# A histogram of clipped graph edges: 64 high by 64 low digits in two column groups, in place of 32 by 128 in four

**Trace summary.** One profiled execution on the slowest core, in us unless ns is written; L12 is line 12 of the kernel. 1 busy time (PEld: TensorE's weight loads), 2 busy tenths in 40 slices (PEclk: granted clock), 3 DMA queues, 4 the chain that ended last, 5 costly groups with the idle time before them and its releaser, 6 DMA issues. The chain is left out here.

```text
span 923.0 us, 12523 instructions
## 1 busy us (share of the span) xinstructions
PE 602.1 (65%) x4227; PEld 365.6 (40%) x4227; DVE 573.3 (62%) x1280; ACT 271.6 (29%) x520; POOL 332.8 (36%) x384
## 2 busy tenths in 40 slices
PE   6336689568788583066643556624948854989996
PEld 5214456345565372032221212214936533733432
DVE  6976999999975773875564455456342438393222
ACT  1033223212224230233131131321043434445553
POOL 6023222123334124577773777700031201023333
PEclk9997555655879655565555655555556975599999
DMA  6000000000000005011121111100000000000000
GB/s 184 2 1 1 1 1 1 1 1 1 1 1 2 2 0 82 6 36 23 36 36 18 22 23 37 9 1 0 1 1 1 1 0 1 0 1 12 11 11 11
DMA packets 26729, 13.42 MB, mean 15 GB/s; under 512 B 20436, under 2 KB 23861, under 8 KB 26423
## 3 DMA queue, kind: packets, MB, share of 16 engines
q1 hardware_dynamic: 21430, 11.08, 4.6%
q0 software_dynamic: 5248, 1.68, 2.6%
HBM read 11.19 MB, written 1.55 MB: 14 GB/s over the span
## 5 line engine op out<-in xcount | busy, mean ns | idle before, releaser
L1405 POOL DMA_INDIRECT edge_src_row<-src_rows_dram,slot_src_index x160 | 173.2, 1082 | 57.4 <-issue 48.0
L582 POOL TENSOR_TENSOR wa_scores<-wa_scores,wa_max 128x512 f32<-128x512 f32 x32 | 37.1, 1159 | 161.4 <-DVE wa_max L763 161.4
L480 POOL TENSOR_TENSOR ln_xs<-xn,ln_stats 128x256 f32<-128x256 f32 x32 | 21.3, 675 | 155.6 <-DVE ln_stats L453 138.0
L627 PE MATMUL wa_s_ps<-wa_kbd,wa_qk 64*64 64x512 f32 x128 | 55.3, 954 | 29.2 <-issue 29.1
L1820 PE MATMUL moe_h_ps<-xT,moe_w 128*128 (+1 forms) x128 | 63.2, 630 | 1.7 <-ACTq L1902 1.7
L526 PE MATMUL ln_pT<-ident,ln_xs 128*64 128x128 f32 x128 | 30.8, 411 | 50.1 <-POOL ln_xs L480 49.3
L1917 DVE SCALAR_TENSOR_TENSOR moe_weighted<-moe_y_ps,moe_b_cols,moe_G 128x512 f32<-128x512 f32 x32 | 22.5, 746 | 61.1 <-ACT moe_G L1899 60.7
L1519 PE MATMUL moe_h_ps<-xT,moe_w 65*128 65x512 f32 x64 | 57.1, 1043 | 0.0
L1247 DVE TENSOR_TENSOR edge_e<-edge_src_row,edge_dst_row 128x40 f32<-128x40 f32 x16 | 3.2, 200 | 77.1 <-DMA edge_src_row<-src_rows_dram,slot_src_index 77.0
L720 ACT ACTIVATE wa_probsT<-wa_t_ps 128x512 f32<-128x512 f32 x32 | 19.1, 597 | 103.8 <-PE wa_t_ps L635 103.8
L113 DVE TENSOR_TENSOR edge_scratch<-edge_scratch,last_dst_lo 128x3072 bf16<-128x3072 bf16 x28 | 49.0, 1749 | 0.0
(11 more groups left out here) (376 smaller groups left out, 1457.1 us busy)
## 6 DMA issues: line engine op xcount, KB each, us to landing
edge_onehot_T<-slot_lo_dram SPq DMA_DIRECT2D x16, 320.0 KB
edge_src_row<-src_rows_dram,slot_src_index POOLq DMA_INDIRECT x160, 2.6
edge_scratch<-in_L_ffn_edge_index SPq DMA_DIRECT2D x2, 1024.0 KB, 6.2
xrow<-in_x SPq DMA_DIRECT2D x4, 256.0 KB, 7.7
out_h<-h SPq DMA_DIRECT2D x4, 256.0 KB, 2.6
moe_w<-in_L_ffn_W SPq DMA_DIRECT2D x2, 256.0 KB
src_rows_dram<-src_rows SPq DMA_DIRECT2D x1, 320.0 KB
moe_w<-in_L_ffn_W SPq DMA_DIRECT2D x2, 128.0 KB
```

The costliest lines, as they stand in the source:

```text
L582: pool.tensor_tensor(sc[b][:], sc[b][:], bc(mx[b][:], WIN), ALU.subtract).then_inc(shifted, 1)
L627: ins = pe.matmul(s_ps[b][half], qk[b][half, 0, :], kbd[b][half])
L1405: pool.indirect_dma_start(gs[b][:, j, :], None, srow_dram, bass.IndirectOffsetOnAxis(edges.src_index[:, x:x + 1], axis=0))\
```

**Old kernel.**

| what | value |
|---|---|
| median of 3 runs | 923.88 us (923.68 to 924.94) |
| the profiled execution's own time | 924.83 us |
| its span, first to last instruction | 923.0 us |
| PE busy | 602.1 us, 65% |
| DVE busy | 573.3 us, 62% |
| POOL busy | 332.8 us, 36% |
| ACT busy | 271.6 us, 29% |

**Computes.**

```python
def _forward(x, edge_index, W_gat, att_src, att_dst, b_gat, ...):
    h = (x_flat @ W_gat).reshape(M, HEADS, NUM_EXPERTS)
    src = jnp.concatenate([edge_index[0], loops])
    dst = jnp.concatenate([edge_index[1], loops])
    e = jax.nn.leaky_relu(a_src[src] + a_dst[dst], negative_slope=0.2)
    e_max = jax.ops.segment_max(e, dst, num_segments=M)
    ee = jnp.exp(e - e_max[dst])
    denom = jax.ops.segment_sum(ee, dst, num_segments=M)
    msg = h[src] * (ee / (denom[dst] + 1e-16))[:, :, None]
    agg = jax.ops.segment_sum(msg, dst, num_segments=M)...
    scores = _layernorm(agg, ln_gamma, ln_beta).reshape(M, HEADS, NUM_EXPERTS).mean(1)
    ...                                  # top two of four experts, their outputs weighted
```

**Change tried.** Both digits now have 64 values: the high digit is the node shifted right by 6, the low one its last 6 bits. `clo` and `chi` both have 64 rows per column and lie side by side in the room that `clo` had alone. A product has 64 stationary and 64 moving columns and goes in turn to two groups of 64 output partitions. At the end `count_acc` is 64 columns wide; two products with every other column of `fold` put even and odd high digits into the two halves of the output partitions, in place of one with `fold4`, which is gone together with the instruction that made it.

```diff
-        self.after(dve, dve.tensor_scalar(digit, node, 7, None, ALU.arith_shift_right))
+        self.after(dve, dve.tensor_scalar(digit, node, 6, None, ALU.arith_shift_right))
...
-        self.after(dve, dve.tensor_scalar(digit, node, P - 1, None, ALU.bitwise_and))
+        self.after(dve, dve.tensor_scalar(digit, node, D - 1, None, ALU.bitwise_and))
...
-            dve.tensor_tensor(k.fold4[:], k.fold[:, 0:TILES], k.fold[:, TILES:D], ALU.add)
...
-    wide, narrow = P * CCH, TILES * CCH
-    clo = [room[:, b * wide:(b + 1) * wide].rearrange("p (c q x) -> p c q x", c=CCH // 2, x=2) for b in range(2)]
+    wide, half = P * CCH, D * CCH
+    clo = [room[:, b * wide:b * wide + half].rearrange("p (c q x) -> p c q x", c=CCH // 2, x=2) for b in range(2)]
+    chi = [room[:, b * wide + half:(b + 1) * wide].rearrange("p (c q x) -> p c q x", c=CCH // 2, x=2)
+           for b in range(2)]
...
-    count_acc, count_sum = acc[:, 0, HALF:HALF + P], acc[:, 1, HALF:HALF + TILES]
-    grouped = left.rearrange("p c v -> p (c v)")[:, 0:P]
+    count_acc, count_sum = acc[:, 0, HALF:HALF + D], acc[:, 1, HALF:HALF + TILES]
+    grouped = left.rearrange("p c v -> p (c v)")[:, 0:D]
...
-                    g = j % 4 * TILES
-                    ins = pe.matmul(count_acc[g:g + TILES], chi[q][:, j // 2, :, j % 2], clo[q][:, j // 2, :, j % 2], start=False, stop=False,
+                    g = j % 2 * D
+                    ins = pe.matmul(count_acc[g:g + D], chi[q][:, j // 2, :, j % 2], clo[q][:, j // 2, :, j % 2], start=False, stop=False,
                                     skip_group_check=True)
...
-            pe.matmul(count_sum, grouped, k.fold4[:], start=False, stop=False, skip_group_check=True)
+            for x in range(2):
+                pe.matmul(count_sum[x * D:(x + 1) * D], grouped, k.fold[:, x::2], start=False, stop=False,
+                          skip_group_check=True)
```

More of the change, by code:

```diff
@@ L197, in allocate_constants @@
     k.b2_0 = mem.sb("moe0_b2_cols", [P, E0 // 2])
-    k.fold4 = mem.sb("fold_quarters", [P, TILES])
     k.wl1 = mem.sb("attn1_w", [P, 4, D])
@@ L1183, in graph_router @@
     room = edges.scratch[:, 0:3 * EC].bitcast(BF16)
-    wide, narrow = P * CCH, TILES * CCH
-    clo = [room[:, b * wide:(b + 1) * wide].rearrange("p (c q x) -> p c q x", c=CCH // 2, x=2) for b in range(2)]
+    wide, half = P * CCH, D * CCH
+    clo = [room[:, b * wide:b * wide + half].rearrange("p (c q x) -> p c q x", c=CCH // 2, x=2) for b in range(2)]
+    chi = [room[:, b * wide + half:(b + 1) * wide].rearrange("p (c q x) -> p c q x", c=CCH // 2, x=2)
+           for b in range(2)]
     room = room[:, 3 * wide:]
-    chi = [room[:, b * narrow:(b + 1) * narrow].rearrange("p (c q x) -> p c q x", c=CCH // 2, x=2) for b in range(2)]
-    iota_twice = room[:, 2 * narrow:2 * narrow + 2 * P].rearrange("p (q x) -> p q x", x=2)
+    iota_twice = room[:, 0:2 * P].rearrange("p (q x) -> p q x", x=2)
     lo_row = [loop.sb(f"edge_onehot_T{b}", [P, RCH * P], BF16) for b in range(2)]
@@ L1195, in graph_router @@
     xval = loop.sb("more_values", [P, GX, GH, GE + 1])
-    room = room[:, 3 * narrow:].bitcast(F32)
+    room = room[:, 2 * P:].bitcast(F32)
     xolo = room[:, 0:GX * P].rearrange("p (c q) -> p c q", c=GX)
```

**Outcome.** Change in run time: -0.89%.

The changed kernel takes **917.17 us** (median of 4 runs, 914.52 to 917.41), the kernel before beside it 924.41 us (4 runs, 923.68 to 926.84): a ratio of 0.9911, with an interval of 0.9884 to 0.9937 (estimated from all the runs; the quotient of the two medians is 0.9922). The forecast was 918.0 us, with a range from 916.0 to 921.2. The profiled execution of the changed kernel is its fastest, 914.52 us with a span of 912.7.

The account below looks back on a forecast made before the run. POOL's gathers, some held up by DVE's comparisons, were taken to bound the loop. Gathers -5.16, chunk 8 -0.80, loop end +0.2 and first stage -0.1 sum to -5.9 us: median 918.0 us, range 916.0 to 921.2.

Parts of the forecast that it names:

- The hold of a gather: POOL's gathers: one beginning inside a DVE comparison loses the distance to its end less 0.13 us; shorter comparisons gain 5.16 us.
- The second rival: Comparisons don't hold the gathers: POOL's pace stays, only -0.7 us in all, 923.2 us; chance 0.08 (within 0.2%).
- The first rival: Gathers fall differently against the comparisons: 2.8 us back, 920.8 us, or up to 3.8 us more gain, 914.2; chance 0.16.
- x: Start of a chunk's first held gather, counted from the start of its first comparison; 1.10 us in chunk 3, 0.55 in chunk 9.
- Chunk 8: POOL waits there for DVE's indices and the four comparisons lie on the way, so their saving counts in full: -0.80 us.
- The loop as a whole: Gathers held less, -5.16 us over 28 comparisons of each digit, and -0.80 us in chunk 8.
- Products: PE's histogram products, 0.83 us per 24: at worst 3.3 us in two groups, costing the kernel nothing either way.
- The end of the loop: Folding product to counts, PE the path: two half-width products for one; +0.2 us, bounds 0.64 more and 0.2 less.
- The first stage: `fold4` is dropped where DVE is the last engine: -0.1 us.
- the rival by which PE's clock would cost 9.7 us: Image attention: PE's clock stays low for 40 us, stage a quarter longer, +9.7 us, 927.7 us; chance 0.06.
- The bounds named for the range: A quarter of chunks falling differently (+0.7, -1.0), the loop's end (+0.44, -0.4), the runs' spread (+1.06, -0.2): 916.6 to 919.8 us.
- The sentence that the comparison behind a gather's own doesn't hold it: POOL's gathers: a held gather waits only for the comparison it begins in, though the next has already begun.

**Why the prediction was right, point by point.**

**The hold of a gather.** This was the step on which nearly all rested, and it came out to 0.01 us: 1.53 and 1.43 us, chunk 9's 1.22 and 1.43. Leaving the comparisons out took away just what the holds added up to, so the coincidence of times in the earlier trace rows was the cause. The Trainium skill ("SBUF — State Buffer", section "Who interferes with whom") says that a DVE instruction with two inputs in SBUF is in the way of a GpSimd instruction that reads SBUF; the trace agrees, with 12.5 us of holds. The second rival did not come: the comparisons do hold the gathers. The prediction named the Trainium skill's inference on the making of descriptors for that rival, but a gather also reads its indices in SBUF. No run here tells which of the two waits, so the inference by itself is neither shown nor refuted.

**The first rival, gathers that fall differently**, did not cost anything either: in the first execution no gather slipped into a first comparison of the twelve chunks, and x went from 1.01 and 1.02 to 1.10 in chunks 1 and 7.

**Chunk 8**: -0.80 forecast, -0.80 measured, and moving the pieces away showed it by 3.48 us.

**The loop as a whole**: -5.96 forecast (gathers and chunk 8), -6.49 and -6.46 measured. The 0.5 us more lie ahead of `more` (-3.15 where 8 x 0.33 = 2.64 stood), and the trace settles them. In chunks 1 and 7 a gather had begun inside the match of the low digits, here in chunk 1 of the kernel before:

```profile
397.02 0.55 DVE L1272 TENSOR_SCALAR edge_onehot_T<-edge_onehot_T,iota_partition 128x1280 bf16<-128x1280 bf16 x1
397.17 1.21 POOL L1405 DMA_INDIRECT edge_src_row<-src_rows_dram,slot_src_index  x1 [0.30 <-issue]
```

It lost 0.26 us there, and 0.25 us in chunk 7. After the change the gathers that fall near the match in these chunks lose 0.06 and 0.12 us. Holds outside the comparisons fell from 1.24 to 0.94 us in this part of the loop. Those in the comparisons fell by 2.83 in place of 2.64, since in these two chunks x grew by 0.09 and 0.08. The prediction took x to stay as it was.

**Products**: hidden, at 0.85 us; shown by doubling them.

**The end of the loop**: this is the term that was mis-sized. I took +0.2, and the first execution had -1.17. Like for like, with the clock low until 0.7 us before the counts or later, it is 12.15 to 12.25 against 12.28 and 12.44, so the change itself takes 0.03 to 0.3 us off: two folding products of half the width take 0.37 us together, where one took 0.64, near the lower bound that I had named. The rest of the -1.17 was the granted clock, which rose early in the zeros in one execution and not in another. Whether the change makes the early rise likelier (7 of 12 executions with the new end; with the old end it came 0.7 and 0.5 us before the counts in both) stays open.

**The first stage**: -0.1 forecast. From the start of `fold`, which `fold4` added up, to the `pick` cast it was 0.37 us (52.37 to 52.74) and is 0.26 (52.38 to 52.64), so -0.1 there. It can't be followed to the loop: that begins 1.1 us sooner in the first execution and 0.5 in the second, and between 387.0 and 392.3 us in the others.

**The stages behind**: the rival by which PE's clock would cost 9.7 us didn't come. The time from the counts to the end is 309.0 us in both executions of the changed kernel and 310.6 before; other kernels with the new code show 309.0 to 311.3.

**Sum**: the forecast of 918.0 lay between the two medians measured, 917.17 and 919.02. Part of that is luck: the loop gave 0.5 us more than its terms, the end 0.2 to 0.5 us more even at the low clock, and the medians of one kernel differ by 1.9 us. The bounds named for the range add up to +2.2 and -1.6 us, which is 916.4 to 920.2 and not 916.6 to 919.8; the range of 916.0 to 921.2 holds both.

**What was too broad.** The sentence that the comparison behind a gather's own doesn't hold it was true of every gather in the earlier trace rows and of the changed kernel, but not as a rule: with short comparisons it failed for 9 gathers, which were held 2.6 to 3.6 us in place of 0.25 to 0.35. For comparisons cut to 768 elements the same working promised 7.7 us less than the changed kernel; the loop of the profiled execution was 4.5 us longer instead, and its median was 2.3 us lower than that of the changed kernel beside it.

**What to carry to other kernels.**

When an engine that issues indirect transfers is the limit, look at what runs on DVE at the moment each of them starts: the length of that one instruction, and how far into it the transfer begins, set the delay (for all but the nine long gathers here), and DVE's total hardly counts. Shorter instructions can help, but the pattern of starts has to be read again after each change, since a shift of about 0.3 us was worth 11.8 us of the loop between two profiled executions here. Compare a stretch that the change rules (the loop) rather than single times: it came again to 0.03 us in a second execution of the changed kernel and to 0.6 us in one of the kernel with the first comparison whole, where the times of one kernel's executions differ by several us.

**What the runs showed of the hardware.**

A gather that begins 0.07 to 0.17 us into a comparison of 768 elements may be held through all the comparisons that follow without a gap (2.6 us through the rest of eight, 3.6 us through the rest of ten). Counted over the fourteen profiled executions of the twelve kernels: 9 of 27 such gathers were held so; of those that began later into a comparison of 768 elements, 0 of 146; of those that began as early or earlier into one of 1536, 0 of 15; later into one of 1536, 0 of 154. The bound of 0.17 us was drawn after the fact, behind the latest of the nine. So a short comparison and an early start were there each time, and all nine began in the third comparison of their row: 9 of the 19 early ones there, 0 of the 5 early ones in the second comparison of a row of eight or ten, and with a long first comparison in the row 0 of 3. Only two gathers began later into a third comparison, and neither was long, which settles nothing. What makes the hold pass on from one comparison to the next in those cases, which of these conditions it needs, and why it came in only about half of the 19, stays open.
